# First pass of a two-layer graph network: the edge rows are added by the gather's own transfer

## What was changed

The edge rows of a pair are loaded into its slot of `m_all` (16 slots ahead, when the slot's last pair has been summed), and the two indirect transfers of GpSimd, which wait for that load, add the rows of x to what is there. ScalarE's copy to PSUM and VectorE's addition are gone; relu waits for the gather. The load of the same slot now waits for `pair_summed`, which the gather waited for before. The second pass gathers as before; its first loads into `e_all` are issued 16 pairs earlier, since the first pass no longer uses these slots.

```diff
-            for n in range(ERING):
-                sp.dma_start(e_sb[n], edge_rows(n)).then_inc(e_in[n], 16)
+            for n in range(ROUND):
+                sp.dma_start(m_sb[n], edge_rows(n)).then_inc(x_in[n], 16)
...
             def edges_first(n):
                 g, j = divmod(n, PAIRS)
-                if n + ERING < M:
-                    sp.wait_ge(e_moved, n + 1)
-                    sp.dma_start(e_sb[n % ERING], edge_rows(n + ERING)).then_inc(e_in[n % ERING], 16)
...
+                if n + ROUND < M:
+
+                    sp.wait_ge(pair_summed, n + 1)
+                    sp.dma_start(m_sb[n % ROUND], edge_rows(n + ROUND)).then_inc(x_in[n % ROUND], 16)
...
                 for n in range(A_END + 1):
                     edges_first(n)
-                    if n == M:
+                    if n == M - ROUND:
                         prefill()
...
-            def gather(table, sources, n, first=0):
+            def gather(table, sources, n, op, first=0):
...
-                        in_offset=bass.IndirectOffsetOnAxis(ap=sources(g, u), axis=0),
+                        in_offset=bass.IndirectOffsetOnAxis(ap=sources(g, u), axis=0), compute_op=op,
...
             for n in range(2 * PAIRS, M):
-                if n >= ROUND:
-                    pool.wait_ge(pair_summed, n - ROUND + 1)
-                gather(x, lambda g, u: src_p[:, u, g:g + 1], n)
+                pool.wait_ge(x_in[n % ROUND], 16 * (n // ROUND + 1))
+                gather(x, lambda g, u: src_p[:, u, g:g + 1], n, ALU.add)
...
-            def move_edges(i, s):
-                act.wait_ge(e_in[s % ERING], e_used(i, s))
-                if not (known(i) and ROUND * i + s < 2):
-                    act.wait_ge(added, ROUND * i + s - 1)
-                act.copy(e_bank(s)[:], e_all[:, s % ERING, :]).then_inc(e_moved, 1)
-
             def relu(i, s):
-                act.wait_ge(added, ROUND * i + s + 1)
+                act.wait_ge(m_in[s], m_used(i))
                 act.activation(m_sb[s], m_sb[s], ACT.Relu).then_inc(act_made, 1)
...
-            def add_edges(i, s):
-                dve.wait_ge(e_moved, ROUND * i + s + 1)
-                dve.wait_ge(m_in[s], m_used(i))
-                dve.tensor_tensor(m_sb[s], e_bank(s)[:].rearrange("p (t d) -> p t d", d=D), m_sb[s], ALU.add
-                                  ).then_inc(added, 1)
```

More of the change, by code:

```diff
@@ L331, in build @@
         bn_made, acc_zero, w_fused, w_kept = map(sem, ("bn_made", "acc_zero", "w_fused", "w_kept"))
-        e_in, m_in = sems("e_in", ERING), sems("m_in", ROUND)
+        e_in, x_in, m_in = sems("e_in", ERING), sems("x_in", ROUND), sems("m_in", ROUND)
         ez_in, z_out = sems("ez_in", 2), sems("z_out", 2)
         z_kept0, z_kept, z_put = map(sem, ("z_kept0", "z_kept", "z_put"))
-        e_moved = sem("e_moved")
         added, act_made, act_high, act_low, z_made = map(sem, ("added", "act_made", "act_high", "act_low", "z_made"))
@@ L385, in z_bank @@
             return bank[4 + s % ZBANKS]
-        def e_bank(s):
-            return bank[4 + s % 2]
         ahead_bank = bank[6:8]
@@ L402, in w_bank @@
             return v_bank(c, 0)
-        def e_used(i, s):
-            return 16 * (2 * i + s // ERING + 1)
         def e_used_again(i, s):
             each = 32 if s % PAIRS == 2 else 16
-            return each * (2 * i) + each * (s // ERING + 1) + 16 * (M // ERING)
+            return each * (2 * i) + each * (s // ERING + 1)
         def m_used(i):
@@ L499, in node_b @@
                     if ending(c):
-                        sp.wait_ge(added, 2 * M - PAIRS)
+                        sp.wait_ge(added, M - PAIRS)
                     elif c and not apart_b(c):
@@ L522, in prefill @@
             def prefill():
-                sp.wait_ge(e_moved, M)
                 for n in range(ERING):
@@ L578, in _ @@
             for n in range(2 * PAIRS):
-                gather(x, lambda g, u: src_0[:, g, u:u + 1], n)
+                pool.wait_ge(x_in[n % ROUND], 16)
+                gather(x, lambda g, u: src_0[:, g, u:u + 1], n, ALU.add)
             pool.wait_ge(lists_made, 2)
             for n in range(2 * PAIRS, M):
-                if n >= ROUND:
-                    pool.wait_ge(pair_summed, n - ROUND + 1)
-                gather(x, lambda g, u: src_p[:, u, g:g + 1], n)
+                pool.wait_ge(x_in[n % ROUND], 16 * (n // ROUND + 1))
+                gather(x, lambda g, u: src_p[:, u, g:g + 1], n, ALU.add)
             def deviation(m, rows, at, n):
@@ L608, in _ @@
                 if n >= ROUND:
-                    pool.wait_ge(added, M + n - ROUND + 1)
-                gather(y_dram, lambda g, u: src_u[:, u, g:g + 1], n, tile_of(*divmod(n, ROUND)))
+                    pool.wait_ge(added, n - ROUND + 1)
+                gather(y_dram, lambda g, u: src_u[:, u, g:g + 1], n, ALU.bypass, tile_of(*divmod(n, ROUND)))
             rows = CHUNK // BLK
@@ L767, in gelu @@
             def gelu(i, s):
-                act.wait_ge(added, M + ROUND * i + s + 1)
+                act.wait_ge(added, ROUND * i + s + 1)
                 if s % PAIRS == 3 and not (known(i) and ROUND * i + s < ZBANKS):
@@ L786, in first_pass @@
                     relu(i, s)
-                after = (i, s + 2) if s + 2 < ROUND else (i + 1, s + 2 - ROUND)
-                if not known(i) or ROUND * after[0] + after[1] < M:
-                    move_edges(*after)
                 q, j = divmod(s, PAIRS)
@@ L827, in relu_general @@
                 for j in range(PAIRS):
-                    move_edges(i, PAIRS * q + j)
                     relu(i, PAIRS * q + j)
@@ L848, in _ @@
             with act.Else():
-                move_edges(0, 0)
-                move_edges(0, 1)
                 rounds(act, first_pass, *LOOP_A, A_END)
@@ L903, in node_a @@
                     if ending(c):
-                        if c == R:
-                            pe.wait_ge(added, M - 1)
-                        else:
+                        if c > R:
                             pe.wait_ge(z_kept0, G)
@@ L920, in node_a @@
                     if ending(c):
-                        if c == R:
-                            pe.wait_ge(added, M)
-                        else:
+                        if c > R:
                             pe.wait_ge(z_kept, G)
@@ L1528, in first_pass_general @@
             def first_pass_general(i, q):
-                for j in range(PAIRS):
-                    add_edges(i, PAIRS * q + j)
                 all_windows(rel_p, 0, i, q, KD + 1)
@@ L1540, in first_pass @@
                 q, j = divmod(s, PAIRS)
-                if not known(i) or i * ROUND + s < M:
-                    add_edges(i, s)
                 before = (i, q - 1) if q else (i - 1, PER_ROUND - 1)
```

## The program it belongs to

```python
def _L0_gnn_ref(x, edge_index, edge_attr, W1, b1, W2, b2, ...):
    src, dst = (edge_index[0], edge_index[1])
    msg = jax.nn.relu(x[src] + edge_attr)
    agg = jax.ops.segment_sum(msg, dst, num_segments=x.shape[0])
    conv_out = x + agg
    h = x + conv_out
    f = _bn(h, ...)
    f = jax.nn.gelu(f @ W1.T + b1, approximate=False)
    f = f @ W2.T + b2
    return _bn(h + f, ...)

def _L1_gnn_ref(node_embeddings, edge_index, edge_embeddings, ...):
    h = node_embeddings[src] + edge_embeddings
    h = jax.nn.gelu(h @ W1m + b1m, approximate=False)
    messages = h @ W2m + b2m
    agg = jax.ops.segment_sum(messages, dst, num_segments=n)
    ...
```

## Where the time went without the edit

| what | value |
|---|---|
| time, median of 3 runs | 2656.84 us (2656.51 to 2657.81) |
| the profiled execution's own time | 2655.21 us |
| its span | 2653.4 us |
| mean granted TensorE clock | 0.900 |
| TensorE matmul busy | 2023.4 us (76%) |
| GpSimd busy | 1624.7 us (61%) |
| VectorE busy | 1456.3 us (55%) |
| ScalarE busy | 1310.0 us (49%) |
| DMA over the span | 566.93 MB, mean 214 GB/s |

### One profiled run, no edit

One profiled execution on the slowest core, in us unless ns is written; L12 is line 12 of the kernel. 1 busy time (PEld: TensorE's weight loads), 2 busy tenths in 40 slices (PEclk: granted clock), 3 DMA queues, 4 the chain that ended last, 5 costly groups with the idle time before them and its releaser, 6 DMA issues.

```text
span 2653.4 us, 37413 instructions
## 1 busy us (share of the span) xinstructions
PE 2023.4 (76%) x9234; PEld 1641.8 (62%) x9234; DVE 1456.3 (55%) x3208; ACT 1310.0 (49%) x2691; POOL 1624.7 (61%) x1689
## 2 busy tenths in 40 slices
PE   3778777787787787777547878777777777777878
PEld 2566666666666666656436666666666666666666
DVE  3355545455454544545435666666566566566666
ACT  4555545455554555555224444444454445445453
POOL 6666666666666666664466666666666666656650
PEclk8889989999899898999868988999998989989997
DMA  6788887888888888887446666666666666666661
GB/s 214 253 270 263 265 255 257 278 261 265 261 255 271 262 265 263 254 276 234 147 138 182 181 181 185 178 184 187 175 184 188 178 181 185 183 177 187 185 188 48
DMA packets 347352, 566.93 MB, mean 214 GB/s; under 512 B 48104, under 2 KB 213604, under 8 KB 347284
## 3 DMA queue, kind: packets, MB, share of 16 engines
q1 hardware_dynamic: 267098, 347.29, 43.1%
q0 software_dynamic: 79824, 218.08, 26.7%
q10 hardware_dynamic: 362, 0.85, 0.1%
HBM read 499.54 MB, written 66.49 MB: 213 GB/s over the span
## 4 chain that ended last, share of the span: by engine, by line
PE 29%; another core or an unknown queue 25%; DVE 18%; issue 16%; DVEq 6%; ACT 4%; DMA 1%; ACTq 0%; SPq 0%; POOL 0%; POOLq 0%
PE bank L999 8%; PE bank L1055 7%; DVE m_lo L1325 4%; PE bank L1024 4%; DVE sel L1250 3%; PE bank L1072 3%; DVEq L1269 3%; DVE m_all L1307 2%; PE bank L969 2%; ACT m_all L739 1%; DVE st_n L1329 1%; PE bank L896 1%; DVE bank L1319 1%; PE bank L981 1%
## 5 line engine op out<-in xcount | busy, mean ns | idle before, releaser
L564 POOL DMA_INDIRECT m_all<-y_scratch,src_u x831 | 802.2, 965 | 492.8 <-DVE bank L1319 259.7
L564 POOL DMA_INDIRECT m_all<-in_x,src_p x816 | 798.4, 978 | 415.1 <-issue 218.2
L999 PE MATMUL bank<-m_all,sel 128*128 128x257 f32 x1664 | 490.2, 419 | 152.7 <-ACT m_all L739 94.2
L1055 PE MATMUL bank<-w1m_sb,e_all 128*128 128x256 f32 x2076 | 564.3, 416 | 1.1 <-issue 0.9
L1319 DVE TENSOR_TENSOR bank<-bank,m_all 128x512 f32<-128x512 f32 x416 | 289.9, 697 | 499.8 <-remote 364.0
L1072 PE MATMUL bank<-m_lo,sel 128*128 128x256 f32 x831 | 286.8, 365 | 303.5 <-DVE m_lo L1325 247.7
L999 PEld LDWEIGHTS bank<-m_all,sel 128*128 128x128 f32 x1664 | 323.0, 206 | 266.1 <-issue 170.9
L1024 PE MATMUL bank<-w1m_sb,ez 128*128 128x256 f32 x1248 | 365.6, 420 | 124.5 <-issue 124.0
L1055 PEld LDWEIGHTS bank<-w1m_sb,e_all 128*128 128x128 f32 x2076 | 417.1, 213 | 55.7 <-issue 2.3
L1072 PEld LDWEIGHTS bank<-m_lo,sel 128*128 128x128 f32 x831 | 172.2, 207 | 340.8 <-issue 281.4
L1024 PEld LDWEIGHTS bank<-w1m_sb,ez 128*128 128x128 f32 x1248 | 255.3, 210 | 186.8 <-issue 149.4
(11 more groups left out here) (176 smaller groups left out, 2027.2 us busy)
## 6 DMA issues: line engine op xcount, KB each, us to landing
e_all<-in_edge SPq DMA_DIRECT2D x416, 256.0 KB
e_all<-in_edgeT SPq DMA_DIRECT2D x208, 256.0 KB
ez<-in_edgeT SPq DMA_DIRECT2D x104, 384.0 KB
z_scratch<-zc SPq DMA_DIRECT2D x104, 384.0 KB
e_all<-z_scratch SPq DMA_DIRECT2D x104, 256.0 KB
e_all<-in_edgeT SPq DMA_DIRECT2D x104, 128.0 KB
e_all<-z_scratch SPq DMA_DIRECT2D x104, 128.0 KB
m_all<-y_scratch,src_u POOLq DMA_INDIRECT x831
```

The lines of the kernel that those rows point to most:

```text
L564: pool.indirect_dma_start(out=m_sb[n % ROUND][:, t, :], out_offset=None, in_=table, in_offset=bass.IndirectOffsetOnAxis(ap=sources(g, u), ...
L999: return pe.matmul(psum[:, 0:D + 1], selection[:, u, :].bitcast(F32), m_all[:, slot, u % 2, 0:D + 1], start=(u == 0), stop=(u == TILES - 1 ...
L1055: last = pe.matmul(z_bank(s)[:, t * D:(t + 1) * D], eT_sb[s % ERING][:, k, t * P:(t + 1) * P], w1m_sb[:, k, :], start=(k == 0), stop=(k == ...
```

## Measured

New time over old: 1.1134, so slower.

The changed kernel took 2957.76 us (median of 8 runs, 2951.42 to 2963.62) against 2656.68 us for the kernel before in the same measurement: 1.1134 times as long, 95% interval 1.1118 to 1.1150, or 301 us more. The profiled execution has a span of 2958.7 us at a mean granted TensorE clock of 0.848.

The account below looks back on a forecast made before the run. The DMA engines, loaded by the addition's second read, were to pace the first pass: about 0.15 us more a pair, 63 us in all, second pass unchanged, giving 2720 us, range 2560 to 2835.

Parts of the forecast that it names:

- The step that failed: First-pass adding gathers: the second read loads the DMA engines, which then set the pace; likeliest about 0.15 us more a pair.
- 0.15 us more a pair: First pass: likeliest slowdown, between the second read costing as much as the first and half; 63 us in all.
- a costlier descriptor: GpSimd's gathers: would act like added DMA load, as GpSimd has only 0.48 us of waiting a pair to give.
- The price in the DMA engines: First-pass adding transfers also read their destination: 104 us more at full cost; at half cost, DMA engines reach 95%.
- the second read doubles the gather's load: Gather queue's 26.8% counted twice: DMA engines reach 108% of 2.98 us, or 3.23 us a pair.
- The gain that was set against it: First pass, link from addition to relu: TensorE's wait of 30.2 us in 400 removed, at most 94 us saved.
- the rival of the prediction: Addition costs the transfer nothing, TensorE no longer waits for relu: 94 us earlier, 2563 us; any faster outcome had 0.37.

Follow-up runs that it names:

- run 2669: Changed kernel with first-pass edge rows after the first 16 pairs loaded into the free edge tile, gathers not waiting for them, and plain gathers: 2669.36 us, 1.0039.

## Review

### Why the prediction was wrong

The direction was right and the size was not: 63 us more were forecast, in a range of 2560 to 2835 us, and 301 us more came, at 2957.76.

**The main cause is GpSimd's own time for an adding gather.** An indirect transfer of 128 rows (a gather) that adds keeps GpSimd 1.54 us, against 0.95 us for one that copies; with 0.30 us of issue, two for a pair make 3.7 us, and with the longer ones among them the pace is 3.76 us a pair where it was 2.97. Over 416 pairs that is some 325 us, of which about 30 come back at the seam of the passes. Four runs show it. With the gather freed from its wait for the edge load the changed kernel took 2960 us, the same, and with only the addition taken out of that run 2669 us, 290 us less. With half the bytes to add in the same rows it took 2954 us, the same, so neither the bytes nor the DMA engines' load set the time. With one adding gather of twice the width for each pair, half as many gathers, it took 2588 us.

**The step that failed** is the one that gave the addition's cost to the DMA engines and nothing to GpSimd. The sum had 0.15 us more a pair, paced by the DMA engines; 0.78 us more came, paced by GpSimd. The prediction named a costlier descriptor, so more work of GpSimd for each transfer, in half a sentence, said that GpSimd had 0.48 us a pair to give, and put no price on it. The price was 2 x 0.6 us a pair, 2.5 times that reserve. The rows held the warning: GpSimd was the nearest to its limit, with 2.5 of 2.98 us a pair or 0.83 (the DMA engines had 0.82), since its 0.30 us of issue between gathers are as fixed as the work. Its busy share alone, 0.66, does not show this. An operation of which no run had shown the price, on the engine with the least room, called for a much wider range on the slow side.

**The price in the DMA engines** was seen about right in size. It was assumed that the second read doubles the gather's load, and the load went from 6.4 to 14.2 engine-us a gather. The Trainium skill, "Collectives: The Full Stack", section "The bandwidth ceiling: the fold count and why AG ≠ RS ≠ AR", says of the addition in a ReduceScatter that it takes two source reads where the copy of an AllGather takes one. By that the load would double; the trace agrees in kind, at 2.2 times here and 23.5 against 12.3 engine-us for the wide rows. The reads themselves are not in the trace. The packets' times are, and they point the same way: an adding packet takes 65 ns (median) for 512 B, in the run with half the bytes, and 179 for 2064 B, in the one with twice the width, which is 0.073 ns for each further byte. A plain packet of the direct loads takes 27 ns for 512 B and 121 for 3072 B, 0.037 ns for each, half as much. The rest of the growth would go with the smaller packets, 143 a gather instead of 48. But this load is not what set the end: the DMA engines stood at 0.90 and with less to add fell to 0.73 without any effect. It appears only when GpSimd is relieved: with one gather of twice the width for each pair, the adding kernel took 163 us longer than the copying one.

**The gain that was set against it, up to 94 us from TensorE's wait for relu, did not come.** With the additions taken out and the order of the changed kernel kept, that wait did not vanish but grew, from 30.2 to 57.0 us in 400, and the kernel took 2810 us. With the edge load out of the way as well it took 2669 us, 0.4% more than before, at the same 2.97 us a pair: TensorE's idle time before the sums fell from 48.9 to 22.1 us in 400, and that before another of its products, the second layer's edge product, rose from 35.8 to 58.3. It waited elsewhere. So the rival of the prediction, 2563 us if the addition cost nothing, falls as well. Both runs have SyncE wait for the summed pair before each edge load; whether a kernel without that wait would have gained is not shown.

**A second cost was not seen at all.** In the new order each edge load can start only when its slot is summed, and the gather has to wait until it lands; before, the gather could start as soon as the slot was summed, and the edge rows came ahead through slots of their own. With additions taken out and that order kept the kernel took 2810 us; with the wait taken out too, 2669 us. These 141 us do not add to the 301: under GpSimd's 3.76 us a pair they are hidden, and with the adding gathers freed from the same wait the kernel stayed at 2960 us. At 2810 us, 153 above the kernel before, the change would have lost with a free addition, too.

**Not settled:** what sets the 2.97 us a pair of the kernel before. The same pace came with the copy and the addition gone, though with other waits, so these two are unlikely to set it. One plain gather of twice the width for a pair, half of GpSimd's work, brought 2425 us even with the wait for the edge load. That points to GpSimd's work and issue, but that run also read longer rows from another array, and no run parts the two. Nor is it shown whether an adding gather's 0.59 us more go by its 128 rows or by the transfer.

### What to carry to other kernels

Before moving an addition into a gather, count what the engine that issues the gather pays, with its fixed gap between issues, and compare it with the pace of the loop: here 1.54 + 0.30 us for 128 rows against 0.95 + 0.30. The cost did not change with the bytes of a row, so few transfers of wide rows can afford it where many of narrow rows can't. Ask also what the new order makes a transfer wait for. And removing an engine's wait is worth its time only if nothing else has the same pace: VectorE and ScalarE were half idle, and in the run without additions and without the wait for the edge load, taking 0.69 and 0.58 us a pair from them gave nothing.

### What the runs showed of the hardware that was not expected

- An adding indirect transfer of 128 rows took GpSimd 1.54 us (median) at 512 B, 1 KB and 2 KB a row; a copying one 0.95 us at 1 KB and at 2 KB.
- The addition also breaks up the packets: 143 a gather instead of 48, for the same bytes. In the trace's single packets a copying gather moves 4096 B in one packet of 159 ns (median), an adding one 1024 B in 102 ns; for wide rows it is 4128 B in 160 ns against 2064 B in 179 ns. A plain packet of 1024 B in the queue of direct loads took 46 ns.
- Loaded into the message's slot, whose two tiles do not adjoin, the edge rows came in packets of 1024 B (46 ns, median) instead of 2048 B (84 ns). The two runs with the load out of the gather's way went back to 2048 B, so a part of the 141 us between the two runs without additions could lie there, though the slower of them had a DMA share of only 0.73.
- The DMA share of a stretch can pass 1: it was 1.08 in the run with one wide adding gather for each pair.
- TensorE, waiting longer, was granted less: 0.93 of full speed in 400 to 800 us before and 0.81 after, that is more of the time at 1.2 GHz instead of 2.4. Its sums waited for relu for 115 of the 400 us. This cost the changed kernel nothing in that stretch, as GpSimd waited for no other engine. Waiting alone does not account for the clock: without additions and without the wait for the edge load, at the pace of the kernel before and with 320 us of TensorE work against 315, it was 0.89.
